# Edge attention of a graph layer in 55 batches of eight tiles: new mask, maximum and skew over the engines

**Trace summary.** The page is one execution under the profiler, slowest core; times in us unless marked ns, Lnnn a source line. Parts: engine busy times, 40 slices in busy tenths (PEclk is TensorE's granted clock), DMA queues, the critical chain, the costliest instruction groups (busy, mean ns, idle before and its releaser), DMA issues.

```text
span 3331.4 us, 40723 instructions
## 1 busy us (share of the span) xinstructions
PE 2118.3 (64%) x8676; PEld 1613.4 (48%) x8676; DVE 1631.8 (49%) x4659; ACT 846.4 (25%) x2219; POOL 2020.5 (61%) x2046
## 2 busy tenths in 40 slices
PE   0586766455544554379918867777776663699970
PEld 0354544333333333257715556666665533588860
DVE  6643344355567634310054447777775774300107
ACT  0231221000000002012204445656554401122220
POOL 0577777677777778756656767777776410244430
PEclk9988788666666655589958879999998885699995
DMA  5010000344444551033210034333449700266662
GB/s 147 16 25 2 1 1 2 102 128 129 128 127 127 113 48 29 17 118 111 83 45 18 19 80 104 103 103 102 103 98 77 57 7 32 89 195 199 190 153 109
DMA packets 144994, 277.88 MB, mean 83 GB/s; under 512 B 58182, under 2 KB 75309, under 8 KB 143791
## 3 DMA queue, kind: packets, MB, share of 16 engines
q0 software_dynamic: 81856, 157.04, 22.1%
q1 hardware_dynamic: 61784, 113.88, 10.8%
q10 hardware_dynamic: 1300, 6.40, 0.5%
HBM read 240.59 MB, written 36.58 MB: 83 GB/s over the span
## 4 chain that ended last, share of the span: by engine, by line
PE 30%; POOL 19%; DVE 15%; issue 13%; DVEq 10%; DMA 9%; ACT 2%; POOLq 2%; ACTq 0%; SPq 0%; PEldq 0%
POOL slot L705 16%; PE bank L1151 8%; PE bank L1161 8%; DMA SCR<-tab,gi 7%; PE bank L794 6%; POOL SCR L769 3%; DVEq L1516 2%; DVE WD L1581 2%; POOLq L224 2%; DVE SCR L1510 2%; DVE SCR L1552 1%; PE bank L1362 1%; DVEq L662 1%; PE bank L1367 1%; DMA SCR<-yt 1%
## 5 line engine op out<-in xcount | busy, mean ns | idle before, releaser
L769 POOL DMA_INDIRECT SCR<-tab,gi x960 | 934.1, 973 | 343.0 <-issue 257.3
L705 POOL DMA_INDIRECT slot<-rec,place x782 | 807.6, 1033 | 348.5 <-issue 237.7
L794 PE MATMUL bank<-SCR 128*125 128x256 f32 x896 | 307.6, 507 | 299.9 <-DVE SCR L776 212.2
L794 PEld LDWEIGHTS bank<-SCR 128*125 128x125 f32 x896 | 216.5, 253 | 390.1 <-DVE SCR L776 258.4
L1209 DVE TENSOR_TENSOR xnT<-bank,xnT 128x256 f32<-128x256 f32 x112 | 47.5, 424 | 562.3 <-PE bank L1161 562.3
L1607 PE MATMUL bank<-SCR,WD 128*125 128x256 f32 x1024 | 273.6, 413 | 36.7 <-ACT WD L1595 35.9
L1151 PE MATMUL bank<-xnT,SCR 128*128 128x256 f32 (+1 forms) x896 | 276.8, 464 | 22.5 <-ACT xnT L1183 12.9
L1161 PE MATMUL bank<-SCR 128*128 128x256 f32 x1152 | 261.0, 383 | 18.5 <-ACT SCR L1190 18.5
L1151 PEld LDWEIGHTS bank<-xnT,SCR 128*128 128x128 f32 x896 | 233.4, 322 | 60.2 <-issue 31.8
L1113 POOL DMA_INDIRECT yt<-xnT,toX x112 | 111.1, 992 | 233.3 <-DVE xnT L1209 202.8
L1161 PEld LDWEIGHTS bank<-SCR 128*128 128x128 f32 x1152 | 215.0, 190 | 59.2 <-ACT SCR L1190 23.2
(11 more groups left out here) (277 smaller groups left out, 3580.8 us busy)
## 6 DMA issues: line engine op xcount, KB each, us to landing
SCR<-in_L_ffn_w SPq DMA_DIRECT2D x80, 512.0 KB
SCR<-in_L_ffn_w SPq DMA_DIRECT2D x16, 1024.0 KB
SCR<-tab,gi POOLq DMA_INDIRECT x960, 2.8
slot<-rec,place POOLq DMA_INDIRECT x782
XN<-in_edge_attr SPq DMA_DIRECT2D x48, 256.0 KB, 3.0
hrow<-SCR SPq DMA_DIRECT2D x10, 625.0 KB
SCR<-yt ACTq DMA_DIRECT2D x10, 625.0 KB
xnT<-in_L_ffn_b SPq DMA_DIRECT2D x48, 128.0 KB
```

The costliest lines, as they stand in the source:

```text
L705: p.indirect_dma_start(table, bass.IndirectOffsetOnAxis(ap=place[0:lanes, c:c + 1], axis=0), rec[0:lanes, c, :], None).then_inc(S(f"sent{q ...
L769: p.indirect_dma_start(dst[:, u, :], None, table, bass.IndirectOffsetOnAxis(ap=gi[:, u:u + 1], axis=0)).then_inc(S(f"e_g{w}"), 16)
L794: t.matmul(psum[2 + w % 4][0:R, 0:D], s0[:, u, :], g0[:, u, :], start=(k == 0), stop=(k == GT0 - 1)).then_inc(S("e0_sum"), 1)
```

**Starting point.**

| what | value |
|---|---|
| profiled execution | 3333.19 us, span 3331.4 us |
| edge attention, by the chain of waits | first gather 1944.39 us, last product ends 2668.37 us |
| TensorE busy (span) | 2118.3 us, 64% |
| VectorE busy (span) | 1631.8 us, 49% |
| ScalarE busy (span) | 846.4 us, 25% |
| GpSimd busy (span) | 2020.5 us, 61% |
| in the chain that ended last | PE 30%, POOL 19%, DVE 15%, issue 13%, DVEq 10%, DMA 9% |

**Computes.**

```python
z = h @ W_func.T
concat_z = jnp.concatenate([z[edge_src], z[edge_dst], w], axis=-1)
e = jax.nn.leaky_relu(concat_z @ W_att.T, negative_slope=NEG_SLOPE)[:, 0]
m = jax.ops.segment_max(e, edge_dst, num_segments=N)
e_exp = jnp.exp(e - m[edge_dst])
denom = jax.ops.segment_sum(e_exp, edge_dst, num_segments=N)
alpha = e_exp / denom[edge_dst]
agg = jax.ops.segment_sum(alpha[:, None] * z[edge_src], edge_dst, num_segments=N)
```

**Modification.** Groups have two tiles, 220 in all (440 tiles), handled in 55 batches of four groups; the code is written out and has no loop. GpSimd gathers into a ring of four batches, with the row numbers read straight from the slot table. The mask is one comparison of VectorE per batch (bf16, 1 where a slot's node is another), and ScalarE turns it into the masked scores, one pass per tile (scale -2^100, the score as bias); TensorE transposes each tile. The running maximum of a batch's four groups is one scan, whose value falls by 1e20 where the block changes. The larger exponential is taken without a sum; a column of ones in the gathered rows makes the sum of weights part of the product. The destination's score of every group comes from one product ahead of the stage. Each engine works on batch b and finishes batch b - 1 in one turn.

```diff
-GT0, GT1 = 2, 4
+GT0, GT1 = 2, 2
 EU = 16
-EU1 = 32
+TB = 8
+RING1 = 4
...
-G1 = -(-slots(E, NT, GT1) * GT1 // EU1) * EU1 // GT1
+G1 = -(-slots(E, NT, GT1) * GT1 // TB) * TB // GT1
...
+        def v_block_changes(v):
+            v.tensor_scalar(blk_is[:, :], gbF[0:NT, 0:G1], lane[0:NT, 0:1], None, ALU.is_equal)
+            v.memset(blk_new[:, 0:1], 0.0)
+            v.tensor_tensor(blk_new[:, 1:G1], gbF[0:R, 1:G1], gbF[0:R, 0:G1 - 1], ALU.not_equal)
+            v.drain()
+            v.tensor_scalar(blk_new[:, 1:G1], blk_new[:, 1:G1], FAR, None, ALU.mult)
+            v.drain()
...
+            t.wait_ge(S("a1_zr"), done(NT // U5 - 1, U5 - 1))
+            t.transpose(psum[0][0:NT, 0:R], dcol[:, :], ident[0:R, 0:R]).then_inc(S("a1_dt"), 1)
+            t.wait_ge(S("a1_dT"), 1)
+            t.matmul(psum[1][0:R, 0:G1], dT[0:NT, :], blk_is[:, :], start=True, stop=True).then_inc(S("a1_dg"), 1)
...
+        NB1, GB = T1 // TB, TB // GT1
...
+        def scores(b, pair):
+            return psum[2 * (b % 2) + pair][0:R, :]
+        def p_edges1(p):
+            for t in range(T1):
+                b = t // TB
+                if t % TB == 0 and b >= RING1:
+                    p.wait_ge(S("e1_sum"), GB * (b - RING1 + 1))
...
+                p.indirect_dma_start(g1[:, t % (RING1 * TB), :], None, tab1,
+                                     bass.IndirectOffsetOnAxis(ap=slots_[:, t, 1:2].bitcast(I32), axis=0)
+                                     ).then_inc(S(f"e1_in{b % RING1}"), 16)
+        def v1_far(v, b):
+            if b >= 2:
+                v.wait_ge(S("e1_x"), TB * (b - 1))
+            v.tensor_tensor(far[:, b % 2, :].rearrange("p (k r) -> p k r", k=TB),
+                            iota[:, 1:R + 1].unsqueeze(1).broadcast_to([128, TB, R]),
+                            slots_[:, b * TB:(b + 1) * TB, 0].unsqueeze(2).broadcast_to([128, TB, R]), ALU.not_equal)
+        def v1_scores(v, b):
+            first = b % RING1 * TB
+            v.wait_ge(S(f"e1_in{b % RING1}"), 16 * TB * (b // RING1 + 1))
+            v.tensor_tensor(gs[:, b % 2, :], g1[:, first:first + TB, D], slots_[:, b * TB:(b + 1) * TB, 2], ALU.add
+                            ).then_inc(S("e1_gs"), 1)
+        def v1_max(v, b):
+            for pair in range(2):
+                v.wait_ge(S("e1_dt"), 2 * b + pair + 1)
+                v.tensor_reduce(gmx[:, b % 2, 2 * pair:2 * pair + 2],
+                                scores(b, pair).rearrange("p (w e) -> p w e", w=2), AX_X, ALU.max)
+            v.drain()
+            g, q = slice(b * GB, (b + 1) * GB), b % 2
+            after = slice(b * GB + 1, (b + 1) * GB + 1)
+            v.tensor_tensor(gmx[:, q, :], gmx[:, q, :], dG[:, g], ALU.add)
+            v.drain()
+            v.scalar_tensor_tensor(lk[:, q, :], gmx[:, q, :], 0.01, gmx[:, q, :], ALU.mult, ALU.max)
+            v.drain()
+            v.tensor_tensor_scan(mrun[:, after], blk_new[:, g], lk[:, q, :], mrun[:, b * GB:b * GB + 1],
+                                 ALU.add, ALU.max)
+            v.drain()
+            v.tensor_tensor(fall[:, q, :], mrun[:, g], blk_new[:, g], ALU.add)
+            v.tensor_tensor(bsA[:, q, :], dG[:, g], mrun[:, after], ALU.subtract)
+            v.scalar_tensor_tensor(bsB[:, q, :], dG[:, g], 0.01, mrun[:, after], ALU.mult, ALU.subtract)
+            v.drain()
+            v.tensor_tensor(fall[:, q, :], fall[:, q, :], mrun[:, after], ALU.subtract).then_inc(S("e1_max"), 1)
+        def v1_prob(v, b):
+            for pair in range(2):
+                j = 2 * b + pair
+                v.wait_ge(S("e1_exp"), j + 1)
+                v.tensor_tensor(E1[:, j % 2, :], E1[:, j % 2, :], E2[:, j % 2, :], ALU.max).then_inc(S("e1_p"), 1)
+        def v1_acc(v, b, pair, blocks):
+            for w in range(2 * pair, 2 * pair + 2):
+                g = b * GB + w
+                v.drain()
+                v.wait_ge(S("e1_sum"), g + 1)
+                a = turn(AGGW[:, ds(blocks[w], 1), :])
+                v.scalar_tensor_tensor(a, a, rsc[:, b % 2, w:w + 1], psum[6 + g % 2][0:R, 0:ROW1], ALU.mult, ALU.add
+                                       ).then_inc(S("e1_acc"), 1)
         def v_e1(v):
...
+            for b in range(NB1 + 2):
+                if b < NB1:
+                    v1_scores(v, b)
+                if b >= 2:
+                    v1_acc(v, b - 2, 1, blocks[b - 2])
+                if b < NB1:
+                    v1_max(v, b)
+                if 1 <= b <= NB1:
+                    v1_prob(v, b - 1)
+                if b + 1 < NB1:
+                    v1_far(v, b + 1)
+                if 1 <= b <= NB1:
+                    if (b - 1) % 2 == 0:
+                        n = min(2, NB1 - (b - 1))
+                        loaded = load_blocks(gblk1, (b - 1) * GB, n * GB)
+                    blocks[b - 1] = loaded[(b - 1) % 2 * GB:][:GB]
+                    v1_acc(v, b - 1, 0, blocks[b - 1])
+        def a1_scores(a, b):
+            q = b % 2
+            a.wait_ge(S("e1_gs"), b + 1)
...
+            for k in range(TB):
+                a.activation(xe[:, q, k, :], far[:, q, k * R:(k + 1) * R], ACT.Identity,
+                             bias=gs[:, q, k:k + 1], scale=-BIG).then_inc(S("e1_x"), 1)
+        def a1_exp(a, b):
+            q = b % 2
+            a.wait_ge(S("e1_max"), b + 1)
+            a.activation(rsc[:, q, :], fall[:, q, :], ACT.Exp)
+            for pair in range(2):
...
+                for w in range(2):
+                    at = slice(w * GS, (w + 1) * GS)
+                    u = 2 * pair + w
+                    a.activation(E1[:, j % 2, at], scores(b, pair)[:, at], ACT.Exp, bias=bsA[:, q, u:u + 1])
+                    k = a.activation(E2[:, j % 2, at], scores(b, pair)[:, at], ACT.Exp, bias=bsB[:, q, u:u + 1],
+                                     scale=0.01)
+                k.then_inc(S("e1_exp"), 1)
+        def a1_turned(a, b):
+            for pair in range(2):
...
+                a.copy(Ps[:, j % 2, :, :], psum[4 + j % 2][:, :].rearrange("p (k r) -> p k r", k=2 * GT1)[:, :, 0:R]
+                       ).then_inc(S("e1_ps"), 1)
         def a_e1(a):
...
+            for b in range(NB1 + 1):
+                if b < NB1:
+                    a1_scores(a, b)
+                if b >= 1:
+                    a1_exp(a, b - 1)
+                    a1_turned(a, b - 1)
+        def t1_scores(t, b):
+            for pair in range(2):
...
+                    t.wait_ge(S("e1_x"), b * TB + u + 1)
+                    j = t.transpose(scores(b, pair)[:, k * 128:(k + 1) * 128], xe[:, b % 2, u, :], ident[:, :])
+                j.then_inc(S("e1_dt"), 1)
+        def t1_turn(t, b):
...
+        def t1_sum(t, b, pair):
+            j = 2 * b + pair
+            t.wait_ge(S("e1_ps"), j + 1)
+            for w in range(2):
+                g = 2 * j + w
+                if g >= 2:
+                    t.wait_ge(S("e1_acc"), g - 1)
+                for k in range(GT1):
+                    m = t.matmul(psum[6 + g % 2][0:R, 0:ROW1], Ps[:, j % 2, w * GT1 + k, :],
+                                 g1[:, (g * GT1 + k) % (RING1 * TB), :], start=(k == 0), stop=(k == GT1 - 1))
+                m.then_inc(S("e1_sum"), 1)
         def t_e1(t):
...
+            for b in range(NB1 + 2):
+                if b >= 2:
+                    t1_sum(t, b - 2, 1)
+                if b < NB1:
+                    t1_scores(t, b)
+                if 1 <= b <= NB1:
+                    t1_turn(t, b - 1)
+                    t1_sum(t, b - 1, 0)
```

More of the change, by code:

```diff
@@ L28 @@
 BIG = 2.0 ** 100
-LOWEST = -1e20
+FAR = -1e20
 TOKS = ((0, 2), (2, 3))
-GT0, GT1 = 2, 4
+GT0, GT1 = 2, 2
 EU = 16
-EU1 = 32
+TB = 8
+RING1 = 4
 def slots(count, blocks, gt):
@@ L95, in gps_kernel @@
         X = sb("X", [R, NT, D])
-        AGG = sb("AGG", [R, NT, D])
+        AGGW = sb("AGG", [R, NT, ROW1])
+        AGG = AGGW[:, :, 0:D]
         XN_all = sb("XN", [128, NT, D])
@@ L103, in gps_kernel @@
         ident = sb("ident", [128, 128])
-        nident = sb("nident", [128, 128], BF16)
         ones = sb("ones", [128, 128])
@@ L116, in gps_kernel @@
         no_edge = sb("no_edge", [LANES, 1])
-        gi = sb("gi", [128, EU1], I32)
-        slots_ = sb("slots", [128, T1, 3])
+        gi = sb("gi", [128, EU], I32)
+        slots_ = sb("slots", [128, max(T0, T1), 3])
         gblk0 = sb("gblk0", [128, G0], I32)
@@ L155, in gps_kernel @@
         nodeI = c(NT, rows=R, dt=I32)
+        laneI = c(1, dt=I32)
         spareI = c(M1, dt=I32)
@@ L192, in gps_kernel @@
         LG = sb("LG", [R, NT, X1])
-        dm = sb("dm", [R, NT, 3])
-        den = sb("den", [R, NT])
+        dcol = sb("dcol", [R, NT])
+        den = AGGW[:, :, D + 1]
+        lane = sb("lane", [128, 1])
+        blk_is = sb("blk_is", [NT, G1])
+        blk_new = sb("blk_new", [R, G1])
         has = sb("has", [R, NT])
@@ L754, in a_rows @@
         def a_rows(a, ph, i, w):
-            gt, per = (GT0, EU) if ph == "e0" else (GT1, EU1)
+            gt, per = GT0, EU
```

(153 more changed lines are left out.)

**Effect.** Run time went down by 1.8%.

The changed kernel takes 3268.07 us (median of 4 runs, 3265.97 to 3271.57), against 3329.03 us before, measured beside it: a ratio of 0.9818 (95% interval 0.9801 to 0.9835), 61 us less. In the trace the edge attention runs from the first gather at 1943.93 us to the end of the last product at 2603.15 us (2599.26 + 3.89), 659 us where it took 724. Those 65 us are nearly the whole gain of the profiled executions (span 3331.4 to 3264.7 us, 67 us).

A forecast was written before the change was run, and what follows sets the result against it. A circle through the engines was taken to bound each batch: 55 x 11.8 = 649 us plus 28 us gives 677 us for the edge attention, 47 less than 724. Forecast 3284 us, range 3205 to 3350.

The forecast's parts named there:

- Gathers bound the old stage, one each 1.27 us: Edge attention before the change: GpSimd's row gathers set the pace, 79 starting in 100 us of an undisturbed stretch.
- The time forecast for a kernel that only the gathers bound, 3196 us: Edge attention, gathers still the bound: 440 x 1.27 = 559 us, some 30 us of filling and emptying, 589 us.
- The slow end is empty tiles that all gather one row: End of the old edge attention: only 63 gathers start while DMA is busy 95%, taken as empty tiles gathering one row.
- A circle through the engines sets the batch, 11.8 us: Each new batch: dependent steps across engines take 11.4 us plus some 0.4 of handovers, against 10.2 for eight gathers.
- the seven small VectorE operations with drains: Term of the batch's circle: seven small VectorE operations with five drains, estimated at 2.2 us.
- 1.4, 0.7 and 0.6: Terms of the batch's circle, in us: two maxima 1.4, transposition 0.7, copy 0.6.
- The 0.4 us added for handovers: Term of the batch's circle: some 0.4 us of handovers on top of 11.4 us.
- 2.1 were taken: Term of the batch's circle: two groups of TensorE products of 1.07 us each, 2.1 us.
- Filling and emptying: Ends of the new edge attention: 28 us for the first gathers and the last batches, added to 649 us.
- The strongest way to the other side: a lower clock, a circle of 13.5 us, 3375 us: TensorE, busy some 60% in bursts, gets a lower clock; circle 13.5 us, kernel some 3375 us; slower given 0.15.

**Why the prediction was right, and where its sums were off.**

The kernel became 61 us faster; 47 us were forecast. The main cause is the number of tiles: dropping 64 empty tiles from the old kernel, and changing nothing else, took it from 3329 to 3224 us, 105 us. The changed kernel, with 8 tiles fewer still, takes 3268 us, so its new mask, maximum and skew lose 44 of these us or more. They do so because a batch of eight tiles closes in a circle of 11.4 us where the gathers alone need 10.4 (386 in 500 us in two variants of it in which they set the pace).

- *Gathers bound the old stage, one each 1.27 us.* Right: 312 gathers in 400 us, 1.28 us. The time forecast for a kernel that only the gathers bound, 3196 us, was 23 to 32 us too low: three variants of the changed kernel that come near that bound took 3219 to 3228 us. In two of them a gather comes each 1.295 us (500/386; some 11 us over 440 tiles): the gathers beside VectorE's comparison for the mask take up to 1.4 us in place of 0.95, and the mean is 993 ns and not 975. And that sum gave the last 28 empty tiles the ordinary 1.27 us, while they land late too: with idle products in TensorE's wait, the scores of the last batches start 12.5 to 13.3 us apart and not 10.4.
- *The slow end is empty tiles that all gather one row.* Right as a reading: naming 128 different rows in the empty slots brought landing down from 16.5 to 2.8 us, DMA's share from 0.99 to 0.34 and the time by 33 us. The forecast never priced these tiles by themselves: as it set the whole new stage against the old stage's 724 us, their cost came out of the sum all the same. At 12 in 20 us, 64 of them are 107 us, which is what their removal measured.
- *A circle through the engines sets the batch, 11.8 us.* Right in mechanism: moving only the next batch's scores ahead of the accumulation, one link of the circle, took 40 us off. That its length came near the measured 11.4 us is luck, since two errors went against each other.
  - The terms were too long. They were read from rows at a mean granted clock of 0.92, and even at 1.00, with TensorE's wait filled by idle products, the circle takes only some 9.8 us: 10.4 us a batch less the 0.55 us that the scores then wait for gathers. In a batch of that kernel the seven small VectorE operations with drains took 1.3 us (2195.19 to 2196.53) where 2.2 were estimated without a row of their own. From the larger exponential to the first product passed 2.1 us (2196.53 to 2198.59) where 1.4, 0.7 and 0.6 were added up, as these steps overlap. The 0.4 us added for handovers did not come on top.
  - The lower clock, left out of the sum, put back some 1.5 us. From the first product to the second accumulation passed 2.8 us in the changed kernel (2202.85 to 2205.69) and 2.2 at a clock of 1.00 (2198.59 to 2200.75), where 2.1 were taken.
  - In all, 55 x 0.4 = 22 us of the forecast were too much. Filling and emptying took some 33 us (659 less 55 x 11.38) and not 28, which hid 5 of them.
- *The strongest way to the other side: a lower clock, a circle of 13.5 us, 3375 us.* The clock did fall, from 0.97 (2000 to 2400 us) to 0.80 (2000 to 2500 us), a mean between its two levels of 1.2 and 2.4 GHz, with waits of 2.8 us in every batch. It cost the circle some 1.5 us, close to the 1.7 that this way assumes. The kernel became faster even so, because the circle that the clock lengthened was some 2 us shorter than forecast. With that wait filled by idle products the clock was 1.00, the batch 10.4 us and the kernel 3219 us. The Trainium skill ("TensorE: Matmul & The Clock Gate", HAM oscillation) says that pauses repeated between bursts of products can put the clock back again and again; this trace, with its 0.80, and that run, with its 1.00, agree.

The chain of waits misled on the way. It went through TensorE's products and its wait for the maximum; taking the larger exponential ahead of the maximum, so that it no longer waits for it, gave 3271 us, nothing. What bound was the way round through ScalarE, which the chain did not name. ScalarE's wait for the scores, 143 us in 500, pointed there, but it is no proof by itself: it was 136 and 137 us in two kernels that were 47 and 49 us faster. The Trainium skill ("Perfetto Trace Analysis", Optimization Strategy) advises to look at an engine's gaps, find what ends them, and make that start sooner. Here it is the gap of an engine busy only 58% that was worth 40 us.

**What to carry to other kernels.**

Before crediting a new pipeline, run the old one with the new amount of work: here padding alone explained more than the gain, and point padded indices at different rows, not all at row 0. When work is batched with a skew of one, add up the whole circle from a batch's first step to the next batch's first step and set it against the batch's time on the slowest engine, with TensorE's links also priced at the clock that pauses in the circle may leave; then start the next batch's first step ahead of the last batch's slowest wait. Where two ways round share links, the chain of waits names one; only opening a link shows which binds.

**What the runs showed of the hardware that was not expected.**

A gather in which all 128 lanes name one row landed after 16.5 us in place of 2.8, with DMA shown 0.92 to 1.01 busy while moving 76 to 79 GB/s; with 128 rows it was 0.35 busy at 103 GB/s. And extra work made the kernel faster: 110 idle products (two in each batch) raised the granted clock from 0.80 to 1.00 and saved 49 us.

A part of the emptying went unforeseen. Behind its last gather GpSimd adds to a tile of 125 x 6400 values, and while it does, VectorE's scores of the last batch but one take 13.6 us in place of 0.17:

```profile
2559.61 13.66 POOL L1889 TENSOR_TENSOR X<-X,g2b 125x6400 f32<-125x6400 f32 x1
2559.70 13.62 DVE L1541 TENSOR_TENSOR SCR<-SCR,slots 128x8 f32<-128x8 f32 x1
```

The kernel before has the same (13.83 us of VectorE beside 13.68 us of GpSimd), and so has every kernel tried here, with 11.6 us or more. It cancels in the comparisons; what moving the addition would win was not tried.
